# Attention row maxima handed over by halves of the queries, and the queue's work around the first of them reordered

**Trace summary.** One profiled execution on the slowest core, in us unless ns is written; L12 is line 12 of the kernel. 1 busy time (PEld: TensorE's weight loads), 2 busy tenths in 40 slices (PEclk: granted clock), 3 DMA queues, 4 the chain that ended last, 5 costly groups with the idle time before them and its releaser, 6 DMA issues. The chain is left out here.

```text
span 1467.6 us, 26735 instructions
## 1 busy us (share of the span) xinstructions
PE 1254.2 (85%) x9347; PEld 720.7 (49%) x9347; DVE 1069.6 (73%) x2801; ACT 785.1 (53%) x1090; POOL 354.0 (24%) x343
## 2 busy tenths in 40 slices
PE   7796999999999999999999784079499589899993
PEld 4443444444444444444433563068256367787873
DVE  5396899999988999999960787733267555666565
ACT  5305778787877778777788452011044253245441
POOL 5410000000000000000000331476222235767552
PEclk9757999999999999999999897555699799889997
DMA  6572221022222112221110014385530000123244
GB/s 196 195 243 79 85 85 56 31 85 85 85 85 85 41 45 85 84 85 56 56 56 2 29 44 137 97 156 135 219 126 1 1 2 30 57 64 83 67 126 127
DMA packets 75533, 125.01 MB, mean 85 GB/s; under 512 B 11684, under 2 KB 46866, under 8 KB 75339
## 3 DMA queue, kind: packets, MB, share of 16 engines
q1 hardware_dynamic: 68299, 110.28, 22.0%
q0 software_dynamic: 7104, 13.02, 3.9%
HBM read 61.16 MB, written 66.29 MB: 87 GB/s over the span
## 5 line engine op out<-in xcount | busy, mean ns | idle before, releaser
L798 DVE TENSOR_REDUCE mx<-psum 128x1 f32<-128x512 f32 x1024 | 620.8, 682 | 57.2 <-PE psum L651 57.2
L750 ACT ACTIVATE probs<-psum 128x1024 f32<-128x1024 f32 x512 | 519.7, 1026 | 162.9 <-PE psum L668 162.1
L651 PE MATMUL psum<-akT,aqT 32*128 32x512 f32 x1024 | 389.7, 528 | 17.0 <-DVE mx L798 7.0
L687 PE MATMUL psum<-probs,vaug 128*32 128x256 f32 x4096 | 332.5, 404 | 0.1
L668 PE MATMUL psum<-aqT,akT 32*128 32x512 f32 x1024 | 260.7, 506 | 15.8 <-DMA aqT<-mT 15.7
L651 PEld LDWEIGHTS psum<-akT,aqT 32*128 32x128 f32 x1024 | 184.0, 193 | 74.2 <-DVE mx L798 56.7
L668 PEld LDWEIGHTS psum<-aqT,akT 32*128 32x128 f32 x1024 | 97.2, 186 | 222.3 <-issue 179.1
L687 PEld LDWEIGHTS psum<-probs,vaug 128*32 128x32 f32 x4096 | 86.2, 110 | 128.0 <-ACT probs L750 72.5
L409 POOL TENSOR_TENSOR vaug<-vrows,bv_sb 128x256 f32<-128x256 f32 x16 | 11.5, 729 | 543.5 <-PE psum L687 543.5
L2085 POOL DMA_INDIRECT pair_rows<-yo,dest x78 | 77.4, 993 | 56.4 <-DVE dest L2584 43.0
L2076 POOL DMA_INDIRECT slot_rows<-slotrows,slot x64 | 62.4, 975 | 30.8 <-issue 14.5
(11 more groups left out here) (306 smaller groups left out, 1837.3 us busy)
## 6 DMA issues: line engine op xcount, KB each, us to landing
slot_rows<-pads SPq DMA_DIRECT2D x32, 585.0 KB
pick_rows<-zeros SPq DMA_DIRECT2D x48, 256.0 KB
yk<-pick_rows SPq DMA_DIRECT2D x8, 1536.0 KB, 7.1
aqT<-query_operands SPq DMA_DIRECT2D x16, 512.0 KB, 4.1
akT<-key_operands SPq DMA_DIRECT2D x16, 512.0 KB, 4.9
xg<-slot_rows SPq DMA_DIRECT2D x78, 65.0 KB
query_operands<-qhi SPq DMA_DIRECT2D x8, 512.0 KB
key_operands<-khi SPq DMA_DIRECT2D x8, 512.0 KB
```

The costliest lines, as they stand in the source:

```text
L651: last = e.matmul(bank[:], qT[u % NG][r, i * P:(i + 1) * P], kT[u % NG][r, c * 512:(c + 1) * 512], start=True, stop=True)
L687: last = e.matmul(ctxp[h * R:(h + 1) * R, q], vaug[g][:, kt, h, :], probs[:, (2 * k + h // 2) % SLOTS, h % 2, q], start=(kt == 0 and part ...
L750: a.activation(probs[:, n % SLOTS, :, :], scores[:, n % 2, :, :], ACT.Exp)\
L798: dve.reduce_max(mx[:, h, i, c:c + 1], bank[:], X_AXIS).then_inc(tp_free, 1)
```

**Starting point.**

| what | value |
|---|---|
| time, median of 3 runs | 1459.81 us (1457.27 to 1470.17) |
| span of the profiled execution | 1467.6 us |
| that execution's granted clock of TensorE, mean | 0.881 |
| PE busy | 1254.2 us, 85% |
| DVE busy | 1069.6 us, 73% |
| of it, row maxima (L798, x1024) | 620.8 us, mean 682 ns |
| ACT busy | 785.1 us, 53% |
| of it, exponentials (L750, x512) | 519.7 us, mean 1026 ns |
| waits of the score matmuls (L668) for DMA into aqT | 15.7 us on PE |

**Computes.**

```python
    j = jnp.arange(key_len, dtype=P.dtype)
    G = -(j[None, None, None, :] - P[..., None]) ** 2 * 2.0 / Z[..., None] ** 2
    ...
    scores = jnp.einsum('bhqd,bhkd->bhqk', q, k) / jnp.sqrt(jnp.float32(D))
    scores = scores + G
    probs = jax.nn.softmax(scores, axis=-1)
    ctx = jnp.einsum('bhqk,bhkd->bhqd', probs, v)
```

**Modification.** The maxima are handed over for each half of a group's queries (4 of 8 query tiles, 32 maxima) where it was the whole group: 32 handovers, each of a single fp32r row per head in row 30 (row 31 stays zero), with one VectorE operation in place of three and one DMA of 16 rows in place of four. The first batch's operand loads are issued in the first stage, before the barrier that ends it. The stores of batches 2 and 3, and the loads of weights for the next stage, are issued behind the handovers of the first two and a half groups; the loads of the next operands move behind the second handover of a group. The number of maxima, score matmuls and exponentials stays.

```diff
--- before.py
+++ after.py
@@ -113,6 +113,10 @@
             sp.wait_ge(halfs, 2)
             fill_constant_rows(sp, t)
             store_operands(sp, t, 0)
+            sp.wait_ge(t["stored"], 16 * FIXED)
+            stores_done(sp, t, 0)
+            for u in range(NG):
+                load_operands(sp, t, 0, u)
 
         @block.gpsimd
         def _(pool):
@@ -480,13 +484,15 @@
         QH = S // 2
         LEAD = 3
         SLOTS = 8
-        M_STEPS = 3
+        HS = STEPS // 2
+        HALVES = 2 * NG
+        HT = TB // 2
         ZERO_FILLS = 48
         qT, kT, loaded = t["aqT"], t["akT"], t["loaded"]
         probs = sb("probs", [P, SLOTS, 2, QH])
-        mx, rowmax = sb("mx", [P, GH, TB, 2]), sb("rowmax", [P, GH, TB])
-        mrow = sb("mrow", [P, GH, 2, TB], F32R)
-        mT = [sb(f"mT{i}", [GH * 2 * TB, P], F32R) for i in range(2)]
+        mx = sb("mx", [P, GH, TB, 2])
+        mrow = sb("mrow", [P, GH, HT], F32R)
+        mT = [sb(f"mT{i}", [GH * HT, P], F32R) for i in range(2)]
         ctxT = [sb(f"ctxT{i}", [P, QH]) for i in range(2)]
         rden = sb("rden", [P, 2, 4, GH])
         att = t["att"]
@@ -502,41 +508,42 @@
 
 
 
-        def maxima(v, steps):
-            lo = STEPS * (v - 1) - LEAD
+        def maxima(w, steps):
+            lo = HS * (w - 1) - LEAD
             out = []
-            for j in range(GH * TB * 2):
+            for j in range(GH * HT * 2):
                 k, r = divmod(j, 4)
                 if k in steps:
-                    out.append((lo + k + (0.1, 0.2, 0.6, 0.7)[r], "X", v, ((2, 3, 0, 1)[r], k // 2, k % 2)))
+                    out.append((lo + k + (0.1, 0.2, 0.6, 0.7)[r], "X", w,
+                                ((2, 3, 0, 1)[r], w % 2 * HT + k // 2, k % 2)))
             return out
 
 
 
-        def maxima_turned(v):
-            return [(STEPS * v - LEAD + 1.2, "M", v, None)]
+        def maxima_turned(w):
+            return [(HS * w - LEAD + 1.2, "M", w, None)]
 
         def context_turned(u):
             return [(8 * u + 10.4, "C", u, None)]
 
-        LAST_ROWS = maxima(0, range(STEPS))[-1][3]
-        ALL, EARLY, LATE = range(STEPS), range(LEAD), range(LEAD, STEPS)
+        ALL, EARLY, LATE = range(HS), range(LEAD), range(LEAD, HS)
+        LAST_ROWS = maxima(0, ALL)[-1][3]
 
         FIRST = maxima(0, ALL) + maxima_turned(0) + maxima(1, EARLY)
 
         def batch_events(first, last):
             out = [] if first else context_turned(-1)
             out += maxima(1, LATE) + maxima_turned(1)
-            for g in range(2, NG):
-                out += maxima(g, ALL) + maxima_turned(g)
+            for w in range(2, HALVES):
+                out += maxima(w, ALL) + maxima_turned(w)
             if not last:
-                out += maxima(NG, ALL) + maxima_turned(NG) + maxima(NG + 1, EARLY)
-            for u in range(2 * NG - 1):
+                out += maxima(HALVES, ALL) + maxima_turned(HALVES) + maxima(HALVES + 1, EARLY)
+            for u in range(HALVES - 1):
                 out += context_turned(u)
             if last:
-                out += [(BS + 1, "C", 2 * NG - 1, None)]
+                out += [(BS + 1, "C", HALVES - 1, None)]
             elif not first:
-                out += [(30.01, "-", None, None), (46.01, "-", None, None)]
+                out += [(30.01, "-", None, None)]
             return out
 
         first_ring = Ring(FIRST)
@@ -562,14 +569,9 @@
 
         @block.sync
         def _(sp):
-            sp.wait_ge(t["stored"], 16 * FIXED)
-            stores_done(sp, t, 0)
-            for u in range(NG):
-                load_operands(sp, t, 0, u)
+            store_operands(sp, t, 1)
             for s in t["spent1"]:
                 sp.sem_clear(s)
-            store_operands(sp, t, 1)
-            load_weights(sp, t["w4"])
             rows = t["ybuf"].rearrange("(p n) d -> p (n d)", p=P)
             slots = t["slots"].rearrange("(p n) d -> p (n d)", p=P)
             PADS = SLOT_ROWS // P // PAD_ROWS
@@ -583,28 +585,33 @@
             PER = ZERO_FILLS // (B * NG)
             assert rows.shape[1] == W * ZERO_FILLS
 
-            for b in range(2, B):
-                store_operands(sp, t, b)
+            def maxima_into_queries(b, w):
+                sp.wait_ge(m_copied, b * HALVES + w + 1)
+                u, hf = divmod(w, 2)
+                row = f32(qT[u][30:P:R, hf * QH:(hf + 1) * QH]).rearrange("h (i q) -> h i q", i=HT)
+                sp.dma_start(row, f32(mT[w % 2][:])).then_inc(m_in, 16)
 
             def body(b, first, last):
                 for u in range(NG):
-                    sp.wait_ge(m_copied, b * NG + u + 1)
-                    for h in range(GH):
-                        sp.dma_start(
-                            f32(qT[u][h * R + 30:h * R + 32, :]).rearrange("l (i q) -> l i q", i=TB),
-                            f32(mT[u % 2][h * 2 * TB:(h + 1) * 2 * TB, :])).then_inc(m_in, 16)
+                    maxima_into_queries(b, 2 * u)
                     for z in range(PER):
                         sp.dma_start(rows[:, bass.ds(((b * NG + u) * PER + z) * W, W)], zeros[:])\
                             .then_inc(zeroed, 16)
                     for z in range(2):
                         pad((b * NG + u) * 2 + z)
-                    if first and u == 0:
-                        for j in range(1, B):
-                            stores_done(sp, t, j)
-                    if (u == 0 and not first) or (u and not last):
-
+                    if not first and u == 0:
+                        sp.wait_ge(pv_done, b * BS)
+                        load_operands(sp, t, b, NG - 1)
+                    maxima_into_queries(b, 2 * u + 1)
+                    if first and u < 2:
+                        store_operands(sp, t, 2 + u)
+                    elif first and u == 2:
+                        load_weights(sp, t["w4"])
+                    if u and not last:
+                        if u == 1:
+                            stores_done(sp, t, b + 1)
                         sp.wait_ge(pv_done, (b * NG + u) * STEPS)
-                        load_operands(sp, t, b + (u > 0), (u + NG - 1) % NG)
+                        load_operands(sp, t, b + 1, u - 1)
             batches(sp, body)
             sp.wait_ge(zeroed, 16 * (ZERO_FILLS + PADS))
 
@@ -634,7 +641,7 @@
                 else:
                     _, was, w, half = ring.events[m]
                     if was == "M":
-                        e.wait_ge(m_copied, b * NG + w + 1)
+                        e.wait_ge(m_copied, b * HALVES + w + 1)
                     else:
                         e.wait_ge(tp_free, ring.emptied(m))
                 if kind == "C":
@@ -644,17 +651,18 @@
                                            t["ident"][:])
                 elif kind == "X":
                     h, i, c = at
+                    g = u // 2 % NG
                     if (h, i, c) == (2, 0, 0):
 
-                        e.wait_ge(loaded[u % NG], (b + u // NG) * 32 + 32)
+                        e.wait_ge(loaded[g], (b + u // HALVES) * 32 + 32)
                     r = slice(h * R, (h + 1) * R)
-                    last = e.matmul(bank[:], qT[u % NG][r, i * P:(i + 1) * P],
-                                    kT[u % NG][r, c * 512:(c + 1) * 512], start=True, stop=True)
+                    last = e.matmul(bank[:], qT[g][r, i * P:(i + 1) * P],
+                                    kT[g][r, c * 512:(c + 1) * 512], start=True, stop=True)
                 elif kind == "M":
-                    e.wait_ge(dve_own, (b * NG + u + 1) * M_STEPS)
+                    e.wait_ge(dve_own, b * HALVES + u + 1)
                     stand_alone(e)
-                    last = e.transpose(bank[0:GH * 2 * TB, 0:P],
-                                       f32(mrow[:]).rearrange("p h l i -> p (h l i)"), t["ident"][:])
+                    last = e.transpose(bank[0:GH * HT, 0:P], f32(mrow[:]).rearrange("p h i -> p (h i)"),
+                                       t["ident"][:])
                 last.then_inc(tp_full, 1)
 
             def score_step(b, n, first):
@@ -700,8 +708,8 @@
                         seen[0] += 1
 
                 for k in range(BS):
-                    if k % STEPS == 0:
-                        e.wait_ge(m_in, (b * NG + k // STEPS + 1) * 16 * GH)
+                    if k % HS == 0:
+                        e.wait_ge(m_in, (b * HALVES + k // HS + 1) * 16)
                     score_step(b, 2 * k, first)
                     events_to(k + 0.5)
                     if (k - 2) % 8 == 0:
@@ -731,8 +739,8 @@
                 a.wait_ge(tp_full, ring.full(n))
                 if ring.after is not None and (ring is not batch0 or u >= 2):
 
-                    a.wait_ge(m_in, (b * NG + u - 1) * 16 * GH)
-                a.activation(mT[u % 2][:], bank[0:GH * 2 * TB, 0:P], ACT.Copy).then_inc(m_copied, 1)
+                    a.wait_ge(m_in, (b * HALVES + u - 1) * 16)
+                a.activation(mT[u % 2][:], bank[0:GH * HT, 0:P], ACT.Copy).then_inc(m_copied, 1)
 
```

(18 more changed lines are left out.)

**After the run.** Run time went down by 2.9%.

The changed kernel takes 1419.21 us (median of 4 runs, 1418.77 to 1423.5) where the kernel before, beside it, took 1458.54 us (1453.72 to 1470.17). The ratio is 0.9711, 95% interval 0.9671 to 0.9751: 39 us less by the medians, 42 by the ratio. The forecast was 1433 us, a gain of 27 us.

What follows compares the result with a forecast made beforehand. VectorE was taken to set the pace where the change acts, a row maximum every 0.60 us. Scores 35.7 us earlier, less 5.6 us, net 30 us; 1459.8 - 30 + 3 = 1433 us, likely between 1417 and 1451.

Steps and rivals of the forecast that it cites:

- The start: Ahead of the first scores: first maximum near 58 us, 44 maxima at 0.60 us, scores from about 85 us, 35.7 us earlier.
- the loop's balance: In the loop of score matmuls: 5.6 us given back for steps with maxima, 3 us lost at handovers, 8.6 us longer.
- the term for twice as many handovers: In the loop: handovers double from 16 to 32, each with fewer operations and transfers; taken as even, 3 us lost in excess.
- the eight more steps that carry maxima: In the loop: eight more steps carry maxima, eight fewer follow the last, at 0.7 us each, 5.6 us given back.
- Even: At the loop's handovers: doubled gaps of about 0.6 us balance fewer VectorE operations, fewer transfers and 12 us of waits.
- The excess over the quiet pace: At the loop's handovers: 3 us lost on top of a doubling otherwise taken as even.
- The strongest way to a slower kernel: After loop handovers: twice as many half-clock TensorE stretches plus waits on 31 handovers, some 35 us, for 1465 us.

**Why the prediction was right or wrong.**

**The start was right, and it is the main cause of the outcome.** The forecast had the first maximum near 58 us, 44 maxima at 0.60 us ahead of the scores, and scores from about 85 us, 35.7 us earlier. Measured: 57.8 us, and 84.5 us against 120.9, 36.4 us earlier. Of the 39 us gained, these are 36.4. That the sum came out to 1 us is in part luck: the handover's VectorE operation took 1.58 us where it takes 0.18 later (the last section shows beside what), and only 42 of the 44 reductions had started when the scores did. Two parts of the change make the 36.4 us together. With the queue's order changed alone, the scores started at 103.8 us and the kernel took 1447 us against 1463; with the halves but the old order they started at 119.3 us, and the kernel took 1457 us, as the transfer of the first maxima stood in the queue until the stores ahead of it were issued, 32 us after its data were ready. Apart, the two parts move the start by 17.1 and 1.6 us; together by 36.4.

The Trainium skill, "DMA: Bandwidth & Descriptors", section "Anatomy of one DMA — SWDGE (gpsimd) path", puts the fixed cost of one transfer at about 2.0 us. The trace comes near it for these transfers too, which SyncE issues: with the halves in the old order 1.8 us passed from the issue to the first matmul that needed the data (117.51 to 119.29). The rest of that handover's wait was the time in the queue.

**The step that failed is the loop's balance, and in it the term for twice as many handovers.** The forecast took that term as even, with 3 us lost in excess, and gave back 5.6 us for the eight more steps that carry maxima: a loop 8.6 us longer. It became 3.5 us shorter (679.0 to 675.5), and these 12.1 us are the miss, to 2 us. Of these, 10.7 stand in the handovers, which took 7.7 us off the loop where 3 more were forecast, and 1.4 in the eight steps. At the quiet pace the handovers were even; what came above that pace fell, where it was to rise. In parts, by the times of the copies of the maxima (a quiet stretch is one where the clock stays at 1.00):

| part of the loop | before | after |
|---|---|---|
| first 14.2 steps, to the copy for step 16 | 40.8 us | 45.8 us |
| from there to the last copy, at the quiet pace | 14 x 42.0 = 588 us | 29 x 20.97 = 608 us |
| the same, above the quiet pace | 11.3 us | 3.2 us |
| from the last copy to the last scores | 38.9 us | 18.4 us |

- The eight steps cost 4.2 us, near the 5.6 forecast: 8 x 2.62 = 21.0 us with maxima, and 16.8 us without (the part behind the last copy took 35.2 us in a kernel with whole groups, one row and one transfer, and 18.4 us after the change).
- "Even" was right for the handovers at the quiet pace: two halves take 41.94 us, a whole group took 42.0, which is 0.8 us over the loop. With whole groups, one row by one operation and one transfer a group took 41.4 us, so the cheaper handover had brought 0.6 us a group, and the second handover of a group costs about the same. But the forecast counted the three VectorE operations and the four transfers as parts of one saving. Put back by themselves the four transfers left a quiet half at 21.0 us, though 15 us of DMA waits came with them, and the kernel at a ratio of 0.977 (0.968 to 0.987), not told apart from the changed kernel's 0.971; the three operations, with both rows made and turned and one sent, raised the quiet half to 21.4 us, the loop by 13.3 us and the ratio to 0.991. They hold up the stream of reductions, which sets the pace; the transfer's wait falls mostly in a time in which TensorE stood anyway (as the 15 us came, 13 us of idle time ahead of its issue went). With both put back the loop was 21.9 us longer.
- The excess over the quiet pace was put 3 us higher. It fell by 8.1 us in the middle, and by 3.8 us more at the last handover (38.9 us before, 35.2 with whole groups and one row), where with no maxima left to work on TensorE stood 1.34 us for the four transfers. Against that stand 5.0 us more in the first 14 steps, where the half clock held longer (29 us in the first 32 us of the loop, where it was 14).

**The half clock.** TensorE's granted clock has the two levels 1.2 and 2.4 GHz, 0.50 and 1.00 in the windows. The timeline of the kernel before at the last handover's late transfer:

```profile
765.18 0.50 PE L668 MATMUL psum<-aqT,akT 32*128 32x512 f32 x2 [1.34 <-DMA aqT<-mT]
...
766.30 0.79 PE L668 MATMUL psum<-aqT,akT 32*128 32x512 f32 x2
...
768.03 0.79 PE L668 MATMUL psum<-aqT,akT 32*128 32x512 f32 x2
```

After the wait of 1.34 us the score matmuls last 0.79 us in place of 0.50. Two windows of the changed kernel at its start follow (length, then busy time of PE, PEld, DVE, ACT and POOL, then PEclk, DMA share and GB/s):

```profile
104.00:108.00 4.00, 4.00 (x26) 1.06 (x22) 2.67 (x4) 2.19 (x3) 0.00 (x0) 0.50 0.00 0
...
112.00:116.00 4.00, 4.00 (x40) 1.44 (x36) 3.49 (x6) 3.05 (x3) 0.00 (x0) 0.84 0.96 317
```

The half clock of the start ends near 113 us, 29 us into the loop. Summed over windows of 4 us, as (1 - PEclk) x 2 x length, TensorE had half clock for this long after the first 32 us of each loop:

| kernel | half clock later in the loop |
|---|---|
| before (two rows, four transfers) | 41 us |
| order alone (two rows, four transfers) | 45 us |
| halves, two rows, four transfers | 34 us |
| whole groups, one row, one transfer | 27 us |
| halves, old order, one row, one transfer | 10 us |
| halves, three operations, one transfer | 10 us |
| changed kernel | 7 us |
| halves, one row, four transfers | 3 us |

The strongest way to a slower kernel was that twice as many handovers bring twice as many such stretches. They became fewer. The 34 to 45 us stand where both the operations and the transfers are heavy, and this goes with most of the 8.1 us. (The 27 us of whole groups with one row hold 7 us in which the half clock of the start went on.) These are one trace each, and what starts a single stretch was not found: some begin at a handover, some at a turning of the contexts that is the same in all kernels.

What half clock costs can be read from 18 executions of the kernel before. They range from 1455.4 us at a mean granted clock of 0.894 to 1477.1 us at 0.876, which is from 308 to 366 us at half clock, and a straight line through them gives 0.34 us of time for each us at half clock. By this, as an estimate, the 34 us fewer later in the loop (41 and 7) are worth 11.6 us, beside the 8.1 + 3.8 = 11.9 us measured, and the 15 us more in its first 32 us are worth 5.1 us, beside 5.0. At the quiet pace alone the changed loop would be 3.4 us longer (4.2 - 0.8); half clock turns that into 3.5 us shorter. What stays open is why those stretches go, not what their going was worth.

**What to carry to other kernels.**

Two changes ahead of the same wait can be worth little apart and much together: halving the work ahead of a handover gave 1.6 us while the queue still held its transfer, and 18 us once the queue was free. Look for both, the time when the data are ready and the time when the issue leaves, before pricing either. In a loop at the pace of one engine, count the small operations on that engine and in front of its feeder's order first: three in place of one cost 0.4 us a handover, and three more transfers alone left the pace as it was, since the wait for them fell in idle time. With three operations and four transfers together the loop lost more than the two apart.

**What the runs showed of the hardware that was not expected.**

A VectorE operation on 128x16 elements took 0.17 to 0.18 us and one on 128x32 0.18 to 0.19 us, so halving the rows hardly made the handover's operations shorter; their number counts. The Trainium skill, "VectorE: DVE Perf Modes", section "The TRN2 errata — SBUF-src ops pay a fixed extra latency per instruction", states a fixed extra latency for each instruction with its source in SBUF; the two durations agree.

The first of these operations in the changed kernel took 1.58 us. It ends with an operation of GpSimd:

```profile
76.29 2.35 POOL L368 TENSOR_TENSOR att<-att,qhi 128x1024 fp32r<-128x1024 f32 x1
...
77.08 1.58 DVE L781 TENSOR_TENSOR mrow<-mx 128x16 fp32r<-128x16 f32 x1
```

The same shows at the first handover of the four other kernels with halves: each such small operation, from SBUF to SBUF, that started while one of GpSimd's ran ended 0.02 to 0.03 us after it, having taken 0.50 to 1.64 us, while the reductions from PSUM kept their 0.60 us beside the same work. With whole groups the first handover came when GpSimd was done, and each operation took 0.18 to 0.19 us. So an earlier handover met work of another engine that the later one had missed, at a price of 1.4 us.

TensorE was at half clock for the first 29 us of the changed kernel's loop, in windows where it shows as busy for 4.00 of 4.00 us; in the kernel with four transfers of one row it rose 12 us into the same loop, and with whole groups and one row only after 39 us. Nothing in the code of that stretch explains the spread, and the 5.0 us that the changed kernel lost there may be another number in another execution: its three others took 1418.8 to 1419.4 us at a mean granted clock of 0.908, where the profiled one took 1423.5 us at 0.902, which is 18 us more at half clock. Those three have no trace that shows where.
